# A drain of TensorE's queue as the carrier of its signals in the expert loop

**Profiler page.** How to read it: one execution, slowest core, us unless ns; L and a number is a source line. 1 busy time by engine, 2 the same in 40 slices (tenths; PEclk the granted TensorE clock), 3 DMA queues, 4 the chain that set the end, 5 groups by cost and what they waited for, 6 DMA issues and landing times.

```text
span 1157.9 us, 17379 instructions
## 1 busy us (share of the span) xinstructions
PE 819.5 (71%) x5116; PEld 707.4 (61%) x5116; DVE 509.5 (44%) x1711; ACT 311.3 (27%) x840; POOL 544.6 (47%) x558
## 2 busy tenths in 40 slices
PE   4988757665767667383168877977787787878476
PEld 2876546455556556352155677867777686768475
DVE  3378465464738464544144442322232222223165
ACT  2232212112222212020023344333333433333112
POOL 0003535455553536466714445565455545555622
PEclk9988868777877867677569977877787877867689
DMA  7020303131310302112232333332232223321197
GB/s 207 1 68 26 109 30 109 35 110 44 103 48 31 101 29 83 31 52 68 69 83 70 81 87 79 79 84 77 79 83 75 80 73 80 79 80 49 45 386 268
DMA packets 89951, 97.49 MB, mean 84 GB/s; under 512 B 21836, under 2 KB 73780, under 8 KB 89859
## 3 DMA queue, kind: packets, MB, share of 16 engines
q1 hardware_dynamic: 67043, 58.45, 17.7%
q0 software_dynamic: 20992, 36.74, 9.5%
q10 hardware_dynamic: 1824, 1.19, 0.3%
HBM read 55.02 MB, written 42.34 MB: 84 GB/s over the span
## 4 chain that ended last, share of the span: by engine, by line
PE 44%; issue 19%; another core or an unknown queue 18%; DVE 10%; ACT 3%; DMA 3%; SPq 1%; ACTq 0%; POOL 0%; DVEq 0%
PE fb L1370 5%; PE fc L1370 5%; PE bb L1349 4%; PE fc L1130 4%; PE ba L1349 3%; PE fa L1130 3%; PE pa L1370 3%; DMA arena<-y_dram 3%; PE fb L1130 2%; PE pb L1370 2%; PE pa L1155 2%; PE fa L1135 2%; PE pb L1155 1%; PE br L1135 1%
## 5 line engine op out<-in xcount | busy, mean ns | idle before, releaser
L451 POOL DMA_INDIRECT y_dram<-arena x272 | 266.9, 981 | 249.9 <-DVE arena L1092 146.6
L432 POOL DMA_INDIRECT rows_dram<-rows x256 | 256.0, 1000 | 189.6 <-DVE rows L913 114.7
L1130 PE MATMUL fc<-arena 128*128 128x128 f32 x384 | 64.6, 322 | 67.0 <-ACT arena L512 55.5
L1370 PE MATMUL fb<-arena 128*88 128x128 f32 (+2 forms) x432 | 69.7, 288 | 54.9 <-issue 54.5
L605 ACT ACTIVATE arena<-weights 128x176 f32 x384 | 99.0, 338 | 33.2 <-issue 32.8
L1103 DVE TENSOR_TENSOR arena<-pb,arena 88x512 f32<-88x512 f32 (+1 forms) x47 | 27.2, 593 | 182.4 <-ACT arena L594 141.6
L1130 PEld LDWEIGHTS fc<-arena 128*128 128x128 f32 x384 | 58.6, 229 | 79.3 <-ACT arena L512 62.0
L423 POOL TENSOR_TENSOR rstd<-var_eps,minus_half 128x2 f32<-128x2 f32 (+1 forms) x24 | 21.4, 891 | 167.7 <-DVE var_eps L648 167.7
L1370 PEld LDWEIGHTS fb<-arena 128*88 128x88 f32 x432 | 54.5, 183 | 67.2 <-issue 66.5
L512 ACT ACTIVATE arena<-fb 128x512 f32<-128x512 f32 x40 | 23.9, 597 | 230.9 <-remote 141.1
L1130 PE MATMUL fb<-arena 128*128 128x128 f32 x384 | 60.0, 307 | 36.1 <-DVE arena L706 34.8
(11 more groups left out here) (297 smaller groups left out, 1528.6 us busy)
## 6 DMA issues: line engine op xcount, KB each, us to landing
arena<-y_dram SPq DMA_DIRECT2D x16, 1024.0 KB, 12.1
arena<-rows_dram SPq DMA_DIRECT2D x192, 76.0 KB
weights<-experts SPq DMA_DIRECT2D x16, 608.0 KB
arena<-rows_dram SPq DMA_DIRECT2D x128, 38.0 KB
y_dram<-arena POOLq DMA_INDIRECT x272
rows_dram<-rows POOLq DMA_INDIRECT x256
xc<-x_chan SPq DMA_DIRECT2D x8, 256.0 KB
x_res<-x_tok SPq DMA_DIRECT2D x8, 256.0 KB
```

The lines of the kernel that those rows point to most:

```text
L432: pool.indirect_dma_start(rows_dram, bass.IndirectOffsetOnAxis(ap=slot_of(a)[:, i, k:k + 1], axis=0), rows[:, NT * a + i, :], None).then_i ...
L451: pool.indirect_dma_start(y_dram, bass.IndirectOffsetOnAxis(ap=go_to[:, t:t + 1], axis=0), y_sb[q % YRING][:, i, :], None, bounds_check=B ...
L1130: mm = pe.matmul(blk(ps, i), lhs(i), rhs(i), start=True, stop=True)
L1370: mm = pe.matmul(to[:, c * cols:(c + 1) * cols], weights_of(q, c // parts(q), c % parts(q), k), xt[m % 2][:, c * cols:(c + 1) * cols], sta ...
```

**Old kernel.**

| what | value |
|---|---|
| median of three runs | 1158.78 us (1157.84 to 1160.0) |
| the profiled execution's own time | 1159.66 us |
| its span in the profile | 1157.9 us |
| TensorE products busy (PE) | 819.5 us, 71% |
| TensorE weight loads busy (PEld) | 707.4 us, 61% |
| VectorE busy (DVE) | 509.5 us, 44% |
| ScalarE busy (ACT) | 311.3 us, 27% |
| GpSimd busy (POOL) | 544.6 us, 47% |
| mean granted TensorE clock | 0.788 of full speed |

**Task.**

```python
H, I, E, TOP_K = 128, 88, 64, 8
def _mlp(x, gw, uw, dw):
    return jax.nn.silu(x @ gw.T) * (x @ uw.T) @ dw.T
x = hidden_states.reshape(B * S, H)
rw = _route(x, gate_w, gate_bias)          # weights of the 8 experts chosen for each token
expert_out = jax.vmap(lambda gw_, uw_, dw_: _mlp(x, gw_, uw_, dw_))(Wg, Wu, Wd)
routed = jnp.einsum('eth,te->th', expert_out, rw)
shared = _mlp(x, Sg, Su, Sd)
out = (routed + shared).reshape(B, S, H)
...
x = _layernorm(x + _L0_attn_ref(x, ...), axis=-1)
x = _layernorm(x + _L0_ffn_ref(x, ...), axis=-1)
```

**Modification.** The three signals of TensorE in the loop of the second part are no longer raised by the last product or transpose of a group, but by a drain instruction placed behind it. The first part and the end of the kernel are as they were.

```diff
@@ down products @@
                             for h in range(parts(q)):
-                                mm = pe.matmul(blk(down_of(m), i), blk(hid_of(q)[h], i)[0:I, :],
+                                pe.matmul(blk(down_of(m), i), blk(hid_of(q)[h], i)[0:I, :],
                                                weights[0:I, bass.ds(at[h][i] + 2 * I, D)],
                                                start=(h == 0), stop=(h == parts(q) - 1))
...
-                    mm.then_inc(S.ye_mm, 1)
+                    pe.drain().then_inc(S.ye_mm, 1)
@@ gate and up products @@
                             for c in range(4 * parts(q)):
-                                mm = pe.matmul(to[:, c * cols:(c + 1) * cols], weights_of(q, c // parts(q), c % parts(q), k),
+                                pe.matmul(to[:, c * cols:(c + 1) * cols], weights_of(q, c // parts(q), c % parts(q), k),
                                                xt[m % 2][:, c * cols:(c + 1) * cols], start=True, stop=True)
...
-                    mm.then_inc(S.gu_mm, 1)
+                    pe.drain().then_inc(S.gu_mm, 1)
@@ transposes @@
                         pe.wait_ge(xq_in[q % RING], 16 * loads_of(q))
-                        turned((fa, br)[n % 2], lambda i: xq[q % RING][:, i, 0:D]).then_inc(S.xt_mm, 1)
+                        turned((fa, br)[n % 2], lambda i: xq[q % RING][:, i, 0:D])
+                        pe.drain().then_inc(S.xt_mm, 1)
                     else:
-                        turned((fa, br)[n % 2], lambda i: rows[:, NT * q[0] + i, 0:D]).then_inc(S.xt_mm, 1)
+                        turned((fa, br)[n % 2], lambda i: rows[:, NT * q[0] + i, 0:D])
+                        pe.drain().then_inc(S.xt_mm, 1)
```

More of the change, by code:

```diff
@@ L1352, in _ @@
                         else:
-                            mm = pe.matmul(blk(down_of(m), i), blk(hid_t[m % 2], i)[0:I, :], shared_down[0:I, q[1], :],
+                            pe.matmul(blk(down_of(m), i), blk(hid_t[m % 2], i)[0:I, :], shared_down[0:I, q[1], :],
                                            start=True, stop=True)
-                    mm.then_inc(S.ye_mm, 1)
+                    pe.drain().then_inc(S.ye_mm, 1)
                 if 0 <= n - 2 < LAST:
@@ L1369, in _ @@
                             for c in range(4 * parts(q)):
-                                mm = pe.matmul(to[:, c * cols:(c + 1) * cols], weights_of(q, c // parts(q), c % parts(q), k),
+                                pe.matmul(to[:, c * cols:(c + 1) * cols], weights_of(q, c // parts(q), c % parts(q), k),
                                                xt[m % 2][:, c * cols:(c + 1) * cols], start=True, stop=True)
                         else:
-                            mm = pe.matmul(to, shared_gu[:, (NS * k + q[1]) * I:(NS * k + q[1] + 1) * I], xt[m % 2], start=True,
+                            pe.matmul(to, shared_gu[:, (NS * k + q[1]) * I:(NS * k + q[1] + 1) * I], xt[m % 2], start=True,
                                            stop=True)
-                    mm.then_inc(S.gu_mm, 1)
+                    pe.drain().then_inc(S.gu_mm, 1)
                 if n < LAST:
```

**Outcome.** The kernel now needs 11.7% more time.

The changed kernel takes 1298.86 us (median, 1285.61 to 1309.02), the kernel before 1159.44 us in the same runs: a ratio of 1.117 with a 95% interval of 1.1124 to 1.1216. That is 139 us more, where 50 us had been forecast, and it lies outside the range.

What follows compares the result with a forecast made beforehand. The prediction took TensorE's own time to set the pace: 234 drains at 0.27 us make 63 us, less a fifth 50 us, on top of 1159 us. It forecast 1209 us, with a range from 1176 to 1246 us.

Steps and rivals of the forecast that it cites:

- The direction and the path: Loop from about 600 us to 1110 us: TensorE sets the pace; slower by over 0.2%, chance 0.87.
- the price of one drain: Each group boundary: drain holds the next weight load until the last product ends, 0.27 us lost, 63 us over 234.
- these reads: Ahead of the down products: addresses no longer read while TensorE works; could add to the loss, no size given.
- The clock: Over the changed loop: more pauses could keep the granted clock low for longer; could add to the loss, no size given.
- The deduction: Stretches short of instructions (19.6% of the chain, 840 to 900 us): boundaries pay little; a fifth off 63 gives 50 us.
- The strongest way to no slowdown: Instruction stream is the limit, catches up during drains; 94 us of "issue" shrink by 50; stays 1159 us; within 0.2%: 0.08.

**Why the prediction was wrong.**

**The direction and the path were right.** The forecast was a slower loop, by time of TensorE's own and not by later signals. No product moved, and with drains added and the signals left on the last products the kernel took 1294.74 us, about as slow as the change.

**The main cause** is that each of the 234 drains stops TensorE's stream: the array empties, and what stood ready behind the group (signal waits, address reads, weight loads) starts only then. In the changed kernel 102 us of the loop's pauses lie between the end of a drain and the next product. With GpSimd's scatters left out of the loop, where TensorE hardly pauses otherwise, the drains alone took the kernel from 976.26 to 1215.81 us. Of the 143.3 us that the loop grew by in the real change, 50.8 are pauses; the rest is 92.5 us of longer busy time. Of this, 54.6 us are the same weight loads, slower because the granted clock was lower. Ends of groups that no longer overlap with the next group are about as much as is left, by an estimate from a round early in the loop: 0.16 us at each of 234 drains, 37 us.

**The step that failed** is the price of one drain. The prediction took 0.27 us, the time by which a weight load used to start ahead of the end of the group before it, and multiplied by 234 to get 63 us. Early in the loop, in a stretch with a granted clock of 1.00, the trace shows 0.39 us behind the gate and up products, 0.49 us behind the down products and 1.01 us behind the transposes; a whole round grew by 1.78 us and not by 0.81. The overlap that is lost is only the first part of the price, 0.16 us in products. The rest, which the prediction put at nothing, is what the sequencer does between the drain's end and the next product, in the median 0.21 us, and 0.88 us where it reads addresses. The dearest place has the address reads for the down products behind it: with all three drains kept and only these reads moved ahead of an earlier drain, that place cost 0.60 us less early in the loop, and the kernel took 1261.32 us, 38 us less. The prediction named these reads and gave them no price. The Trainium skill, "TensorE: Matmul & The Clock Gate", section "Step-by-step: what each phase is for", says that the sequencer does not wait for a product to leave the array and takes up the next instruction meanwhile. By that rule a drain loses all such work ahead and not one weight load; the trace agrees (0.44 us from transposes to down products before, 1.45 after).

The 1.78 us of that round, times 78, are 139 us, the very loss that was measured. This is luck: later in the loop the lower clock added to the price, and pauses that were there before took part of it away.

**The clock** was named and not priced either. Over the loop the granted clock fell from 0.80 to 0.71 with the change and from 0.94 to 0.76 in the kernels without scatters, where the drains are the only difference; with the reads moved it was 0.78. That term, about 55 us of weight loads, is as large as the whole forecast. The prediction's reason, more pauses, is not enough to explain it. With the reads moved the loop has more pauses than the changed kernel, both in time (164.2 us against 149.7) and in number (234 of over 0.2 us against 225), and a higher clock; with a drain behind the gate and up products alone it pauses 171.8 us at 0.79. What in the drains lowers the clock stays open. The Trainium skill, "TensorE: Matmul & The Clock Gate", section "A second HAM failure mode: psum-queue depth-cycling", tells of a kernel in which frequent short pauses between groups of products make the clock swing between its two levels, at a price in throughput. The fall from 0.80 to 0.71 agrees with it, the 0.78 at more pauses does not follow from it.

**The deduction was too small.** The prediction took a fifth off, 13 us, for stretches in which TensorE was short of instructions anyway. Without the scatters, with which these stretches went (98.8 us of pauses became 11.5), the drains cost 239.6 us and not 139. Of these 100 us, about 43 are pauses that the drains did not add because TensorE paused there already, and about 36 are weight loads that the scatters' lower clock had made slow before. The strongest way to no slowdown, that such stretches would absorb the drains, was at work; it was far too weak, since the loop's pauses still grew by 50.8 us.

**Drains don't add up one by one.** Behind the transposes alone they cost 87 us, behind the gate and up products alone 70 us, more in sum than all three. With one drain a round the long pauses of the scatter bursts stand behind it, up to 8.4 us. With three the longest is 5.8 us, but the clock is lower (0.71 against 0.78 and 0.79).

**What to carry to other kernels.**

Put a signal on the last product of a group, not on a drain behind it: a drain costs what the sequencer does up to the next product, not just the tail of the array, here 0.4 to 0.5 us where products or transposes follow and 1.0 us where register reads do. Where a stop of an engine can't be avoided, move reads ahead of it, into time in which the array still has work; here that gave back 38 of 139 us. And look at the granted clock of the stretch when pricing such stops: here the slower clock cost about as much as the added pauses themselves.

**What the runs showed of the hardware that was not expected.**

Bursts of GpSimd's scatters hold up TensorE's instructions. The kernel before issues eight in a row, 1.29 us apart; in one of them TensorE's first pause comes 5.6 us into the burst, after which products come by ones and twos. Leaving out the 272 scatters took it from 1164.44 to 976.26 us (171 us of that in the loop), the loop's pauses from 98.8 to 11.5 us, and its clock from 0.80 to 0.94. What in the scatters does this, the issue on GpSimd or the writes to memory, was not separated, since both were left out. The loading of code does not explain these pauses: the transfers of instructions in the loop of the kernel before coincide with only 3.4 us of them.

In such a burst a drain can outlast the array's work by far. With drains behind the gate and up products alone one of them ended 8.1 us after the last product; with all drains and no scatters none ended more than 0.03 us after it. The records themselves begin while the products still run, so they are longer than that. At the same place without scatters:

```profile
L1364 PEldq DRAIN  x78: 1573/2828/3635, 597.9 to 1142.7; - x78
```
